# Joint key projection of tokens and context, and a reordered prologue, in a two-layer attention kernel

## What was changed

Token and context activations lie side by side in one tile `xcs` (333 columns, loaded by one DMA), and the keys of both are projected together, one group of heads at a time: two steps with two matmul calls of 333 columns each stand where a step with four calls of 256 and a step with four calls of 77 stood. The evictions go from six to four on ScalarE and on VectorE. In the prologue, the high parts of sequence 0 are issued ahead of the middle ones, with the constant rows of buffer 0 before them; VectorE spreads the value bias after the projection of sequence 0; GpSimd clears four further tiles after the low part of sequence 0. For sequences 0 and 1, a matmul with the identity adds the causal mask in PSUM. The four large weights are issued from ScalarE's queue after the maxima of sequence 0.

```diff
+PROJECTS = ((1, (0,), COL_K, S + SE), (1, (1,), COL_K, S + SE), (0, (0, 1), COL_Q, S))
+PROJECTED = (1, 2, 4)
+PE_MASKS = 2
...
-        xTs = [sb(f"xTs{p}", [P, KC, S]) for p in range(2)]
-        cTs = [sb(f"cTs{p}", [P, KC, SE]) for p in range(2)]
+        xcs = [sb(f"xcs{p}", [P, KC, S + SE]) for p in range(2)]
...
+            def high_parts(s):
                 wait(sp, t_ready, T_BANKS * (s.n - 1))
                 if s.n == 0:
+                    sp.wait_ge(const_dve, N_CONST_DVE)
                     sp.wait_ge(dve_clear, 1)
                     sp.wait_ge(pool_clear, 1)
+                    constant_rows(0)
...
+                sp.wait_ge(qk_hi, 4 * (s.n + 1))
                 spread(s, 0, PLACES[0], stack_hi)
 
+            def stack_high(s):
+                if s.n > 0:
+                    high_parts(s)
+
             def stack_middle(s):
+                if s.n == 0:
+                    high_parts(s)
                 wait(sp, t_ready, T_BANKS * (s.n - 1))
                 sp.wait_ge(qk_mid, s.n + 1)
                 spread(s, 1, PLACES[1], stack_mid)
...
                 if s.n == 0:
-                    constant_rows()
-                    other_weights()
+                    sp.wait_ge(pool_clear, 3)
+                    constant_rows(1)
+                    small_weights()
...
-                which, src, width = ((1, xTs, S), (1, cTs, SE), (0, xTs, S))[step]
-                for g in range(GROUPS):
+                which, groups, _, width = PROJECTS[step]
+                for e, g in enumerate(groups):
                     for k in range(KC):
-                        mm = nc.tensor.matmul(dst[:, g * width:(g + 1) * width], wqk[:, k, which, g, :], src[s.par][:, k, :],
-                                              start=g == 0 and k == 0, stop=k == KC - 1, skip_group_check=True)
+                        mm = nc.tensor.matmul(at("project", step)[:, e * width:(e + 1) * width], wqk[:, k, which, g, :],
+                                              xcs[s.par][:, k, 0:width], start=e == 0 and k == 0, stop=k == KC - 1,
+                                              skip_group_check=True)
                 mm.then_inc(qk_ready, 1)
-                if s.n == 0 and step == 2:
-                    bias_fold()
...
+                    if s.n < PE_MASKS:
+                        mm = nc.tensor.matmul(o[:, :, P:S], identb[:, :], causal[:, 0:2, :], start=False, stop=True,
+                                              skip_group_check=True)
...
+                    if s.n < PE_MASKS:
+                        mm = nc.tensor.matmul(o[:, :, :], identb[:, :], causal[:, :, :], start=False, stop=True,
+                                              skip_group_check=True)
...
+            def big_weights():
+                for dst, src in ((wfc, w_fc), (wm, w_m), (w1s, w1T), (w2s, w2T)):
+                    act.dma_start(dst[:, :, :], src).then_inc(w_in, 16)
+
             def max_high(s):
...
                 nc.scalar.activation(mTh[:, :], ob[0:2 * H, 0, 0:S], ACT.Copy).then_inc(mt_hi, 1)
+                if s.n == 0:
+                    big_weights()
...
-            dve.wait_ge(wo_in, 48)
-            for k in range(KC):
-                ins = v.tensor_scalar(bvb[:, k, :], zeros[:, :], bvs[:, k:k + 1], None, ALU.add)
-            ins.then_inc(bvb_ready, 1)
+            def value_bias():
+                dve.wait_ge(wo_in, 48)
+                for k in range(KC):
+                    ins = v.tensor_scalar(bvb[:, k, :], zeros[:, :], bvs[:, k:k + 1], None, ALU.add)
+                ins.then_inc(bvb_ready, 1)
...
             def mask_rows(s, m):
-                if s.n == 0 and m == 0:
+                if s.n < PE_MASKS:
+                    return
...
+            def other_clears():
+                pool.wait_ge(qk_low, 1)
+                g.memset(stack[1][ROW_MASK:ROWS, :, COL_Q:COL_Q + S], 1.0).then_inc(pool_clear, 1)
+                for q in range(QUADS):
+                    pool.wait_ge(pool_clear, 3 + q)
+                    g.memset(pf[q][:, CROSS:QUAD_COLS], 0.0).then_inc(pool_clear, 1)
+                pool.wait_ge(pool_clear, 3 + QUADS)
```

More of the change, by code:

```diff
@@ L87, in wait, with build @@
         eng.wait_ge(sem, value)
-def build(nc, x, xT, ctx_t, ctxT, mask, w_qk, b_qk, w_v, b_v, w_o, b_o, w_fc, b_fc, w_m, b_m,
+def build(nc, x, xcT, ctx_t, ctxT, mask, w_qk, b_qk, w_v, b_v, w_o, b_o, w_fc, b_fc, w_m, b_m,
           g1r, g1, be1r, be1, g2, be2, w1T, b1, w2T, b2, out):
@@ L119, in build @@
         causal = sb("causal", [P, 4, P], BF16)
+        identb = sb("identb", [P, P], BF16)
         half_pow = sb("half_pow", [P, TB])
@@ L267, in load_x @@
                     sp.wait_ge(v_ready, 2 * (s.n - 1))
-                    sp.dma_start(xTs[s.par][:, :, :], xT[s.n]).then_inc(x_in[s.par], 16)
-                    sp.dma_start(cTs[s.par][:, :, :], ctxT[s.n]).then_inc(x_in[s.par], 16)
+                    sp.dma_start(xcs[s.par][:, :, :], xcT[s.n]).then_inc(x_in[s.par], 16)
             def load_tokens(s):
@@ L289, in spread @@
                                  qk_p[:, part_, :, lo:hi]).then_inc(done, 16)
-            def stack_high(s):
+            def high_parts(s):
                 wait(sp, t_ready, T_BANKS * (s.n - 1))
                 if s.n == 0:
+                    sp.wait_ge(const_dve, N_CONST_DVE)
                     sp.wait_ge(dve_clear, 1)
                     sp.wait_ge(pool_clear, 1)
+                    constant_rows(0)
                 if s.n == 1:
@@ L300, in stack_high @@
                              ).then_inc(stack_hi, 16)
-                sp.wait_ge(qk_hi, 6 * (s.n + 1))
+                sp.wait_ge(qk_hi, 4 * (s.n + 1))
                 spread(s, 0, PLACES[0], stack_hi)
+            def stack_high(s):
+                if s.n > 0:
+                    high_parts(s)
             def stack_middle(s):
+                if s.n == 0:
+                    high_parts(s)
                 wait(sp, t_ready, T_BANKS * (s.n - 1))
@@ L319, in store @@
                 sp.dma_start(out[s.n], o_sb[s.par][:, :, :]).then_inc(out_done[s.par], 16)
-            sp.dma_start(xTs[0][:, :, :], xT[0]).then_inc(x_in[0], 16)
+            sp.dma_start(xcs[0][:, :, :], xcT[0]).then_inc(x_in[0], 16)
             sp.dma_start(mask_i[:, :], mask[:, :]).then_inc(mask_in, 16)
@@ L324, in _ @@
             sp.dma_start(bqk[:, :, :], b_qk).then_inc(wqk_in, 16)
-            sp.dma_start(cTs[0][:, :, :], ctxT[0]).then_inc(x_in[0], 16)
             sp.dma_start(wv[:, :, :], w_v).then_inc(wv_in, 16)
-            sp.dma_start(xTs[1][:, :, :], xT[1]).then_inc(x_in[1], 16)
-            sp.dma_start(cTs[1][:, :, :], ctxT[1]).then_inc(x_in[1], 16)
+            sp.dma_start(xcs[1][:, :, :], xcT[1]).then_inc(x_in[1], 16)
             sp.dma_start(wo[:, :, :], w_o).then_inc(wo_in, 16)
@@ L331, in _, with constant_rows @@
             sp.dma_start(bos[:, :], b_o.partition_broadcast(P)).then_inc(wo_in, 16)
[L333 to L341, removed]
+            def constant_rows(p):
+                for r in range(2):
+                    for row, col, width in ((2 * r, COL_K, S), (2 * r + 1, COL_C, SE)):
+                        sp.dma_start(stack[p][ROW_MAX + row:ROW_MAX + row + 1, :, col:col + width],
+                                     ones[0:1, 0:width].rearrange("p (o c) -> p o c", o=1)
+                                     .broadcast_to([1, H, width])).then_inc(const_dma, 16)
             def masks_out():
@@ L346, in masks_out, with small_weights @@
                 sp.wait_ge(mask_out, 16)
[L348 to L351, removed]
+            def small_weights():
+                loads = [(bfc[:, :], b_fc), (b1s[:, :], b1), (b2s[:, :], b2), (g1s[:, :], g1), (be1s[:, :], be1),
+                         (g2s[:, :], g2), (be2s[:, :], be2), (g1b[:, :], g1r.partition_broadcast(P)),
                          (be1b[:, :], be1r.partition_broadcast(P)), (bmb[:, :], b_m.partition_broadcast(P))]
@@ L354, in other_weights @@
                     sp.dma_start(dst, src).then_inc(w_in, 16)
-                assert len(loads) == N_LOADS
             def body(age):
@@ L388, in released @@
                 if use == "project":
-                    return qk_rest, 6 * n + 2 * idx + 2
+                    return qk_rest, 4 * n + PROJECTED[idx]
                 if use == "value":
@@ L415, in released @@
                 return o_done, 2 * n + 2
+            last_use = {}
             def take(s, use, idx=0):
[L419 to L430, removed]
+                place = "o" if use in ("pv", "max") else BANK_OF[use, idx]
+                if place in last_use:
+                    pe.wait_ge(*released(*last_use[place]))
+                last_use[place] = use, idx, s.n
             def project(s, step):
                 if step == 0:
-                    pe.wait_ge(x_in[s.par], 32 * (s.half + 1))
+                    pe.wait_ge(x_in[s.par], 16 * (s.half + 1))
                 take(s, "project", step)
-                dst = at("project", step)
```

(69 more changed lines are left out.)

## What the kernel has to compute

```python
qkv = x @ w_attn + b_attn                       # tokens: q, k, v
w  = causal_softmax(q @ k.T / sqrt(HD))         # self attention, NEG = -1e5 above the diagonal
ck, cv = split(ctx @ w_attn[:, D:] + b_attn[D:])  # context: keys and values, same weights
cw = softmax(q @ ck.T / sqrt(HD) + mask * NEG)  # cross attention
a = 0.5 * ((w @ v) @ w_o + b_o + (cw @ cv) @ w_o + b_o)
n = ln(x + a, g1, be1)
h = ln(n + gelu(n @ w_fc + b_fc) @ w_m + b_m, g2, be2)
X = h + softmax(h @ ctx.T / sqrt(D)) @ ctx      # second layer
out = relu(X @ W1.T + b1) @ W2.T + b2 + X
```

## Baseline

| what | value |
|---|---|
| median of three runs | 1470.28 us (1467.14 to 1471.97) |
| the profiled execution | 1471.84 us, its span 1470.1 us |
| TensorE (PE) busy | 1392.6 us (95% of the span) |
| VectorE (DVE) busy | 1112.2 us (76%) |
| GpSimd (POOL) busy | 1024.1 us (70%) |
| ScalarE (ACT) busy | 941.3 us (64%) |
| chain that ended last | PE 89%, DVE 4%, DMA 3% |
| from 0 to 66 us: PE busy, in stretches | 8.87 of 20, 4.90 of 20, 17.03 of 26 us, granted clock 0.93, 0.59, 0.65 |
| from 600 to 642 us: PE, DVE busy | 42.00 of 42 us, 34.13 of 42 us, granted clock 1.00 |

### Profiler output for the unedited kernel

How to read it: one execution, slowest core, us unless ns; L and a number is a source line. 1 busy time by engine, 2 the same in 40 slices (tenths; PEclk the granted TensorE clock), 3 DMA queues, 4 the chain that set the end, 5 groups by cost and what they waited for, 6 DMA issues and landing times.

```text
span 1470.1 us, 34964 instructions
## 1 busy us (share of the span) xinstructions
PE 1392.6 (95%) x13572; PEld 1213.0 (83%) x13572; DVE 1112.2 (76%) x2638; ACT 941.3 (64%) x1921; POOL 1024.1 (70%) x561
## 2 busy tenths in 40 slices
PE   3569999999999999999999999999999999999986
PEld 2457888888888888888888888888888888887775
DVE  4577877878887787888877878887778888877541
ACT  1235776666677666667776666677666667775652
POOL 5168777777886777778777777886777778776750
PEclk7688999999999999999999999999999999999998
DMA  6954545666554466655445666554466655445000
GB/s 96 156 63 53 64 58 71 79 80 65 59 70 65 63 80 79 80 54 68 66 66 66 80 80 70 57 69 62 62 79 80 80 54 68 67 56 57 21 20 14
DMA packets 111363, 98.37 MB, mean 67 GB/s; under 512 B 11008, under 2 KB 89824, under 8 KB 110944
## 3 DMA queue, kind: packets, MB, share of 16 engines
q1 hardware_dynamic: 111200, 96.15, 51.4%
HBM read 28.72 MB, written 8.40 MB: 25 GB/s over the span
## 4 chain that ended last, share of the span: by engine, by line
PE 89%; DVE 4%; DMA 3%; ACT 1%; issue 1%; POOL 1%; SPq 1%; DVEq 0%; ACTq 0%; POOLq 0%
PE bank L600 15%; PE bank L612 14%; PE o_bank L559 9%; PE bank L440 8%; PE bank L461 4%; PE bank L655 4%; PE bank L526 4%; PE bank L665 4%; PE bank L533 4%; PE bank L489 4%; PE bank L581 4%; PE bank L567 3%; PE bank L501 3%; DMA stack<-mTl 2%; PE bank L465 2%; PE bank L529 2%
## 5 line engine op out<-in xcount | busy, mean ns | idle before, releaser
L1202 POOL TENSOR_TENSOR pf<-pf 128x2560 f16<-128x2560 f32 x128 | 570.5, 4457 | 6.1 <-ACT pf L803 0.6
L803 ACT ACTIVATE pf<-bank 128x512 f32<-128x512 f32 (+1 forms) x640 | 350.1, 593 | 92.8 <-PE bank L533 47.0
L1007 DVE TENSOR_REDUCE mx<-bank 128x2 f32<-128x512 f32 (+3 forms) x576 | 362.9, 650 | 19.6 <-PE bank L501 16.0
L1196 POOL TENSOR_SCALAR_AFFINE_SELECT pf<-pf 128x1024 f32<-128x1024 f32 x128 | 140.0, 1094 | 307.2 <-ACT pf L803 307.2
L600 PE MATMUL bank<-nT,wfc 128*128 128x256 f32 x1024 | 249.3, 387 | 1.1 <-DVE o_sb L1088 1.1
L612 PE MATMUL bank<-wm,hid 128*128 128x256 f32 x1024 | 245.4, 383 | 0.0
L988 DVE TENSOR_TENSOR bank<-bank,causal 128x256 f32<-128x256 f32 (+1 forms) x384 | 192.9, 518 | 62.1 <-PE bank L489 58.6
L612 PEld LDWEIGHTS bank<-wm,hid 128*128 128x128 f32 x1024 | 187.2, 190 | 22.1
L600 PEld LDWEIGHTS bank<-nT,wfc 128*128 128x128 f32 x1024 | 185.1, 191 | 21.7 <-issue 1.4
L837 ACT ACTIVATE hid<-bank,bfc 128x256 f32<-128x256 f32 x256 | 106.1, 469 | 102.1 <-PE bank L600 101.7
L559 PE MATMUL o_bank<-vp,pf 128*128 128x49 bf16 (+1 forms) x5120 | 163.6, 185 | 0.9 <-POOL pf L1202 0.9
(11 more groups left out here) (100 smaller groups left out, 2342.9 us busy)
## 6 DMA issues: line engine op xcount, KB each, us to landing
stack<-qk_p SPq DMA_DIRECT2D x128, 166.5 KB, 7.3
stack<-qk_p SPq DMA_DIRECT2D x64, 294.5 KB, 5.0
stack<-qk_p SPq DMA_DIRECT2D x128, 128.0 KB, 6.1
xTs<-in_x_chan SPq DMA_DIRECT2D x32, 256.0 KB, 2.5
xt<-in_x_tok SPq DMA_DIRECT2D x32, 256.0 KB, 3.3
out<-o_sb SPq DMA_DIRECT2D x32, 256.0 KB, 3.4
cTs<-in_ctx_chan SPq DMA_DIRECT2D x32, 77.0 KB, 2.5
ct<-in_ctx_tok SPq DMA_DIRECT2D x32, 77.0 KB
```

What stands on the lines that cost most here:

```text
L803: nc.scalar.activation(dst, src, ACT.Exp, scale=HD ** -0.5).then_inc(t_done, 1)
L1007: v.tensor_reduce(dst, src, AX_X, ALU.max, negate=True).then_inc(s_done, 1)
L1202: g.tensor_tensor(low(pf[q][:, :]), pf[q][:, :], high(pf[q][:, :]), ALU.subtract).then_inc(pl_ready, 1)
```

## A guess before measuring

The prediction took TensorE to bound the steady state and summed 10.5 (joint keys) + 6 (prologue) + 5 (sequence 0's masks) + 2 (sequence 1) - 1.5 (weights) = 22 us saved: 1448 us, 1439 to 1459 us 8 times in 10.

## Measured

The kernel needs nearly the same time, 0.32% more.

The changed kernel takes 1473.27 us (median of 20 runs, 1468.66 to 1477.37) against 1468.40 us for the kernel before (20 runs): a ratio of 1.0032, with a 95% interval of 1.0022 to 1.0042. It is slower by about 5 us, where 22 us less had been forecast. A second series on another chip put it at 1469.91 against 1469.01 us, a ratio of 1.0015 (1.0001 to 1.0028): the sign holds, and the size lies between 1 and 5 us.

What follows compares the result with a forecast made beforehand.

Steps and rivals of the forecast that it cites:

- TensorE bounds the steady state, so a matmul saved there is time saved: Steady state: joint key projection takes 2.25 instead of 2.58 us, saving 0.33 us a sequence, some 10.5 us over 32.
- I charge 1.5 us: Prologue: 2.5 MB of weights leave ScalarE's queue as the maxima go out, delaying their 2.86 us DMA; 1.5 us lost.
- The bias spread and the high parts first, 6 us: Prologue: spread moved back, high parts first, low part not behind GpSimd's clears; issues 5 to 6, first scores 6 us earlier.
- The masks by TensorE, 5 us for sequence 0: Sequence 0's row maxima, bound by VectorE: leaving out twelve masks takes 6.1 us off it, of which 5 counted.
- Sequence 1, 2 us: Sequence 1, which overlaps with other work: a gain of 2 us.
- 11.5 us with the weights charged: Prologue and first sequences: the terms 6 + 5 + 2 us, less 1.5 us for the weights.
- the forecast's 0.34 us: Steady state: the joint keys' saving on TensorE per sequence, written as 0.33 us in the forecast.
- The strongest way to the other side: Joint matmuls save nothing (hidden weight loads) while weights delay maxima and next stack by 20 us or more: about 1476 us.
- The chance of 0.03: Whole kernel: the forecast's chance that the change makes it slower by over 0.3%.

## Afterwards

### Why the prediction was wrong

The forecast was 22 us less, 1448 us; measured were 1473.27 us, 0.32% above the kernel before, and 0.15% above it in a second series. The main cause is one short round trip that the forecast took for fixed or for covered: each sequence sends its row maxima from PSUM by ScalarE and a DMA into the operand of the next matmuls, the numerators. In the prologue the first sequence's maxima were ready 7.35 us earlier, but the large weights now shared the DMA with them, the trip took 13.64 instead of 2.86 us, and the numerators started 3.4 us later than before. In each steady iteration the change shortened the work that covers this trip, and of the 0.34 us saved some 0.04 were left. With the four large weights back on SyncE's queue, issued 25 us earlier, the kernel took 1464.55 us, with the queries' projection at the head of the iteration 1463.62 us, with both 1456.59 us: 16.7 us below the changed kernel, 13.3 below its second series. Some 5 us of what the order gives have another way, told below.

- **Step that failed first: "TensorE bounds the steady state, so a matmul saved there is time saved" (10.5 us).** The size of the matmuls was right: two joint calls' steps take 2.24 us where the tokens' and the context's keys took 2.58. But the step at the head of the iteration went from 1.73 to 1.12 us, and the one further on from 0.85 to 1.12. After the transposes of the maxima, TensorE has only this step, a quarter of the MLP's second matmul (1.73 us) and a small product (0.87) until the numerators: 4.33 us before, 3.72 after. The trip took 3.84 us in the iteration shown by the chain (the transposes end at 613.26, the numerators start at 617.10), and some 0.6 us more in about every fourth. So of the 0.61 us saved at the head 0.12 went into waiting, and 0.17 more because the first group of numerators, whose weight load had waited, took 0.61 instead of 0.44 us. The 0.27 us added to the step further on lies on TensorE's chain and takes nearly all of the rest. The mean over 24 iterations went from 42.35 to 42.29 and 42.30 us in the two traces, and was 42.27 with the keys in separate calls again, in the changed prologue. TensorE's weight load waited for the maxima's rows in 28 iterations, 19.2 us in all, against 8 and 5.0 us before.
- The proof is the order of the same calls. With the keys in separate calls, the context's 0.85 us at the head instead of the tokens' 1.73 us made 1496.64 us out of 1468.25: 0.73 us in a typical iteration, 0.93 in the mean. With the joint calls, the queries' 1.73 us at the head took the wait for the maxima's rows out of 21 of the 28 iterations, though it saved only 1.6 us over 24 of them.
- Matmul busy time hid this. TensorE counts as busy for 41.87 of 42 us, against 42.00 before, so it shows the 0.12 us of waiting and not the longer first group. The Trainium skill, in "Trainium Kernel Development and Optimization", section "Performance Expectations", calls matmul busy time a bad metric for how close a kernel is to roofline, because matmuls are pipelined. The trace agrees: the waits of the weight loads show what the 41.87 us do not.
- **Step that failed second: the weights, "I charge 1.5 us".** The mechanism was named, the size was off by seven: the maxima's DMA took 13.64 instead of 2.86 us, 10.8 us more, and 13.93 to 15.67 us in the four other traces with the weights on ScalarE's queue. With the weights sent ahead, from SyncE's queue, it took 7.08 us and 8.7 us came off the end (5.4 against the second series). The Trainium skill says in "DMA: Bandwidth & Descriptors", section "Queues, rings and completion order", that each DMA engine goes round the queues that have work. The trace agrees as far as it shows, since a second queue did not take the weights out of the maxima's way.
- Not seen by the forecast: the landing of the first maxima hardly depends on when they leave. With the weights behind them, in five traces, they landed between 72.6 and 74.5 us. Where the weights go first, they landed 14.2 to 15.2 us after the last issue of the parts of sequence 1's queries and keys, which go ahead of them in SyncE's queue: that issue ended 11.4 us ahead of them in the kernel before, 8.0 us with the weights put back and 5.1 us with the queries first as well, and the DMA took 2.86, 7.08 and 10.06 us. By these three traces a part of what the prologue saves ahead of the maxima is lost even without the weights; no run moved those parts.
- **The bias spread and the high parts first, 6 us: the size right, the way in part another.** The first scores started 5.1 us earlier, at 37.06 instead of 42.16 us. The issues moved up by 3.8 us (the first) to 5.0 (the last), but the parts landed only 1.5 us earlier, at 36.92 instead of 38.41. The other 3.6 us come from the context's values: before, this step stood between the parts and the scores, since it waited for the high parts through ScalarE and VectorE, and in the changed kernel it ran at 28.87 us.
- **The masks by TensorE, 5 us for sequence 0: too high.** From the first scores to the transposes passed 20.6 us (37.06 to 57.67) after 22.9 (42.16 to 65.02), 2.3 us less. VectorE bounded only a part of that stretch any more. From 47.95 to 51.70 us TensorE did: scores of 0.43 and a mask of 0.43 us by turns, at a granted clock of 0.50, are 0.86 us a bank, where VectorE's maximum takes 0.69. The 7.35 us that were left at the transposes then went into the 10.8 us of the DMA.
- **Sequence 1, 2 us: not seen.** From the first numerators to the second transposes passed 32.8 instead of 33.5 us. No run took the masks or the moved clears out alone, so which of the prologue's terms is worth what stays open. Together they were to give 11.5 us with the weights charged; the fifth transposes came 0.4 us earlier.
- Of the queries' order, some 5 us fall in the first four iterations, before TensorE bounds the kernel: the fifth transposes start at 226.68 instead of 231.81 us. The chain there goes through VectorE: the first residual sum starts at 122.51 us behind the queries' eviction in the changed kernel, and at 117.98 us right behind the output projection with the queries first. The gain of a steady iteration with the queries first is only 0.12 us (42.13 for 42.25), since a joint step in the queries' old place uncovered VectorE's maximum for 0.21 us. That the forecast's 0.34 us is to be had in full was not shown.
- "The strongest way to the other side" had both places in it, joint matmuls that save nothing and weights that hold up the maxima, and gave 1476 us. Its reason for the first, weight loads that the narrow calls had hidden, is not what the traces show: the joint steps took the 1.12 us forecast. The chance of 0.03 was too small: the slack could have been read before, 4.33 us of cover over a trip that took 4.0 us for the first sequence (ScalarE's copy at 65.44 us, landed at 69.45).

### What to carry to other kernels

On an engine that runs its list in order, a chain of gapless matmuls says only that every wait is covered, not by how much. Before work is made shorter, find the round trips that this work covers, and the slack of each; if the slack is less than the saving, put another step in its place. Before work is moved up ahead of a transfer, see what the DMA still has to move: a transfer that leaves earlier need not land earlier. And do not send bulk loads when a small transfer on the critical path goes out: here another queue did not keep them apart.

### What was not expected of the hardware

A transfer of 16 KB took 2.66 us in the steady state, 7.08 and 10.06 us with a stack of parts ahead of it in its queue, and 13.64 to 15.67 us with 2.5 MB on another queue besides. Single trips of the steady state were late, with waits of 1.2 to 2.2 us, without a load in the program that differs from other iterations; six of eight traces have one.

The granted clock accounts for part of the spread between traces. From 1340 to 1350 us it was 0.83 in the first trace of the changed kernel, that is, part of the stretch was at 1.2 instead of 2.4 GHz, and 1.00 in its second trace; TensorE had been idle for about a tenth of the 10 us ahead in both (8.93 and 9.09 us busy). The last iteration, from 1334 us, took 41.86 us in the first trace and 40.00 in the second: 1.9 us for the same kernel. The kernel before went with the first (0.83, 41.91 us), the one with the keys in separate calls with the second (1.00, 40.32 us).
